# A two-layer graph network: the first layer's edges counted and ranked by source as well, then summed in pairs of tiles; node tiles of 128 instead of 125

## The chip, the cores and the metric

The kernel runs on one core of a Trainium2 chip, in one launch. The metric is the device time of that core in microseconds, median of the runs shown. Its engines are TensorE (PE in the rows; PEld is its weight load), VectorE (DVE), ScalarE (ACT), GpSimd (POOL, which issues the indirect transfers here) and SyncE (SP, which issues most plain transfers); the DMA engines move the data.

## The reference, cut to what matters

There are N = 12500 nodes and E = 212500 edges (src, dst), sorted by dst. A node has D = 160 numbers: 64 scalars and 32 vectors of 3.

```python
# first layer: the receiving node of an edge is src, the giving one is dst
xj0, xj1 = split(node_features[dst])
e0, e1 = edge_attr4[:, 3:4], edge_attr4[:, None, :3]
m0 = (xj0 e0 wm000 + I3 * <xj1, e1> wm110) / sqrt(96)      # 64 scalars
m1 = (xj0 e1 wm011 + xj1 e0 wm101) / sqrt(96)              # 32 vectors
msgs = merge(m0 + xj0 lm0 / 8, m1 + xj1 lm1 / sqrt(32))
agg = segment_sum(msgs, src, N)
# node stage: bilinear products of node_features and agg, 64x64x64 and 32x32 paths
x = node_features + node_features + merge(u0 + ud0, u1 + ud1)
x = layernorm(x)
# second layer: a gated convolution; weights of an edge come from edge_attr16 by a
# two-layer network, messages are summed by dst; then linear maps, a norm and the output
```

## The kernel before

All engines run their own instruction streams over a series of stages and meet through semaphores.

**Node maps.** 50 pairs of 125-node tiles. VectorE regroups x (`rearrange_x`), TensorE transposes and multiplies (`transpose_a`, `products`), ScalarE copies the result, POOL's queue stores it to `prodtab`, rows of DP = 544 words (2176 bytes): the maps of the node that an edge needs, before they are scaled by the edge's four attributes. SP clears the two accumulation tables `acc0` meanwhile.

**Counting.** `count_tiles` (line 699) compares the bucket (dst // 128) of 32 x 128 edges with all 98 bucket numbers on VectorE, 52 times; `count_buckets` adds the hits up on TensorE. A tally makes from them how many 256-row slots each bucket needs (`lastrow`, `keep`, `carry`).

**First layer's edges**, 208 steps of RING = 8 tiles of 128 edges. POOL (`edge_traffic`, lines 487 to 518) gathers 128 rows of `prodtab` by dst for a tile (line 494) and later adds the tile's 128 message rows into one of two tables by an accumulating scatter (line 504). VectorE builds the messages (`edges_b`, lines 798 to 803) and finds edges of one tile that have the same src (`match_tile`, lines 629 and 632), TensorE adds those into one row, ScalarE copies the sums out. In the same steps the edges are ranked by dst for the second layer: `find_buckets` (line 755) compares, `rank_tiles` forms running counts on TensorE, and `rank_half` (lines 768 to 777) adds a carry, multiplies by the hits and reduces, four tiles at a time. The result, `recrow`, is the row at which the record of an edge will stand.

**Node stage**, NT = 100 tiles of 125 nodes. SP loads x and the two partial sums (`load_c`), VectorE adds them (`prepare`), and all engines form the products (`scalar_products`, `products_dve` line 845, `half_products`). In 98 of the tiles POOL also scatters 17 x 128 records of 22 words to `rectab` (`place_records`, line 552): attributes, dst within its bucket, src.

**Layer-1 maps**, then the **second layer's edges** in 928 pairs of 128-row blocks: SP loads the records of two pairs, POOL gathers two blocks of `ftab` (line 579), VectorE makes a 128 x 128 selection (`of_node`, line 967) and the messages, ScalarE scales by direction (line 1469), TensorE multiplies selection and message, VectorE adds the running total of the bucket (`add_pair`), SP stores it to `acctab`. Pairs of a bucket are neighbours, so that the last row of a bucket holds its sum. With these inputs 878 pairs hold edges and 50 none. **Finish**: POOL copies a column of `lastrow` (line 596) and gathers the sums (line 601).

`looped` peels the first turn of a loop; `wait` leaves out waits for nothing.

Of the kernel before, what the change touches and what calls it, by code (L numbers as in the profile page):

```python
# [23 lines left out]
P = 128  # L24
# [7 lines left out]
NT = N // NP  # L32
# [3 lines left out]
DP = D + D + 3 * S0 + V0  # L36
GD, GA = range(0, 2), range(2, 8)
MAPS = 1 + D
ACC0 = 2
CLEARS0 = ACC0 * (NU + 1)  # L40
# [6 lines left out]
RW = 22  # L47
DF = 3 * 96
DM = D + DF + 1
SC = 17  # L50
NS = 98
TS = NS * SC
# [3 lines left out]
BLANKS = 16 * (QUADS // 4 + 1)  # L56
assert (P - 1) * FULL + TS <= E and T <= TS
assert NT * NP == N and NU * PAIR == N and NU % 2 == 0 and T * P >= E
# [5 lines left out]
def program(nc, x, src, dst, attr16, attr4, nvec, wm000, wm011, wm101, wm110, lm0, lm1,  # L64
# [4 lines left out]
    with ctx:  # L69
# [13 lines left out]
        normed = dram("normed", [N, D])  # L83
# [4 lines left out]
        acc0 = [dram(f"acc0_{c}", [ROWS, D]) for c in range(ACC0)]  # L88
# [4 lines left out]
        trash = sb("trash", [P, 1])  # L93
        trash_i = sb("trash_i", [P, 1], i32)
# [9 lines left out]
        W1 = sb("W1", [96, 96 + 96 + 3 * S0])  # L104
# [18 lines left out]
        lastrow = sb("lastrow", [P, NB], i32)  # L123


        xin = sb("xin", [NP, 4, D])
        xc = sb("xc", [NP, 4, D])
        xT = sb("xT", [P, 2, 2 * NP])
        nv = sb("nv", [NP, 4])
        nout = sb("nout", [NP, 2, 2 * DP])  # L130
# [4 lines left out]
        zzT = sb("zzT", [P, 4, 4 * NP])  # L135
        linear = sb("linear", [NP, D])
        scalarT = sb("scalarT", [S0, NP])
# [8 lines left out]
        pT = zzT[0:96, 0:2, :]  # L146
# [4 lines left out]
        def room(memory, offset, words):  # L151
            return memory[:, offset:offset + words]

        src_f = room(shared, 0, T + RING)
        dst_i = room(shared, 1672, T + RING).bitcast(i32)
        parts = room(shared, 3344, 1024).rearrange("p (s d) -> p s d", s=2)
        sums = room(shared, 4368, RING * D).rearrange("p (j d) -> p j d", j=RING)
        same = room(shared, 5648, 2 * P).rearrange("p (s d) -> p s d", s=2)
        junk = room(shared, 5904, P)
        carry = room(shared, 6032, NB)  # L160
        hits = sb("hits", [P, 2, HALF + 1, NB], bf16)
        ranked = sb("ranked", [P, HALF, NB])

        zzs = room(shared, 0, 2 * 1024).rearrange("p (s u v) -> p s u v", s=2, u=V0)
        agg = room(shared, 2048, 2 * ACC0 * D).rearrange("p (s d) -> p s d", s=2)
# [11 lines left out]

        gathered0 = arena[:, 0:RING * DP].rearrange("p (j d) -> p j d", j=RING)
        gidx = sb("gidx", [P, RING], i32)
        sidx = sb("sidx", [P, RING], i32)  # L180
        keyc = sb("keyc", [P, RING])
        shc = sb("shc", [P, RING * 4])
        toff = sb("toff", [P, RING])
        prev = sb("prev", [P, RING])
        moved = sb("moved", [P, RING])
        place = sb("place", [P, RING])
        first = sb("first", [P, 8])
# [15 lines left out]

        weight = [ctx.enter_context(nc.psum_tensor(f"weight{i}", [P, 2, 512], f32)) for i in range(2)]
# [14 lines left out]
        stage_b = dict(gath=sems("b_gath", RING), used=sem("b_used"), key=sem("b_key"), kT=sem("b_kT"), same=sem("b_same"),  # L219
                       parts=sem("b_parts"), sum=sem("b_sum"), out=sem("b_out"), sidx=sem("b_sidx"), tmp=sem("b_tmp"))  # L220
        cleared0 = sem("cleared0")
        settled0 = sems("settled0_", ACC0)
        n_hot, n_counted, n_cnt, n_own, n_first, n_keep, n_carry = (sem("n_hot"), sem("n_counted"), sem("n_cnt"), sem("n_own"),
                                                                   sem("n_first"), sem("n_keep"), sem("n_carry"))
        n_blank, n_hits, n_rank, n_sum, n_chosen, n_place, n_row = (sem("n_blank"), sem("n_hits"), sem("n_rank"), sem("n_sum"),
                                                                    sem("n_chosen"), sem("n_place"), sem("n_row"))
# [25 lines left out]

        def wait_adds(eng, s, adds):

            wait(eng, s, 16 * adds)
# [27 lines left out]
        def rows(tensor, n):  # L283
            return tensor[bass.ds(n * NP, NP), :]
# [5 lines left out]
        def blocks3(t, c0, w):  # L290
# [10 lines left out]
        loads_a += [(b, wm110.rearrange("u a w -> u (a w)")) for b in blocks3(W1, 192, 64)]  # L301
# [5 lines left out]
            (src_i[:, 0:FULL], src[0:P * FULL].rearrange("(p t) -> p t", p=P)),  # L307
            (dst_i[:, 0:FULL], dst[0:P * FULL].rearrange("(p t) -> p t", p=P)),
            (src_i[0:TAIL, FULL:FULL + 1], src[P * FULL:E].rearrange("(p t) -> p t", t=1)),
            (dst_i[0:TAIL, FULL:FULL + 1], dst[P * FULL:E].rearrange("(p t) -> p t", t=1)),  # L310
# [39 lines left out]
        def load_pair(eng, table, n, s, landed):  # L350

            eng.dma_start(xin[:, 2 * s:2 * s + 2, :].rearrange("p b d -> p (b d)"), pair_rows(table, n)).then_inc(landed, 16)
            eng.dma_start(nv[:, 2 * s:2 * s + 2], pair_rows(nvec, n)).then_inc(landed, 16)
# [6 lines left out]
        def clear_spare(eng, acc, cleared):  # L360
            for c, a in enumerate(acc):
                eng.dma_start(a[N:ROWS, :], zeros[:, 0:a.shape[1]]).then_inc(cleared, 16)

        def quad_rows(q):

            return rectab[bass.ds(q * (4 * P), 4 * P), :].rearrange("(a p r) w -> p a (r w)", p=P, r=2)

# [8 lines left out]
        def _(sp):  # L376
            sp.wait_ge(w_zero, 1)
            for to, frm in loads_a:
                sp.dma_start(to, frm).then_inc(w_a, 16)


            def clear0(n):
                for c, a in enumerate(acc0):
                    sp.dma_start(pair_rows(a, n), zeros[0:NP, 0:2 * D]).then_inc(cleared0, 16)

            node_loads(sp, NU, a_xc,
                       lambda n, s: sp.dma_start(xin[:, 2 * s:2 * s + 2, :].rearrange("p b d -> p (b d)"),
                                                 pair_rows(x, n)).then_inc(a_in[s], 16), clear0)
            clear_spare(sp, acc0, cleared0)
# [4 lines left out]


            for c in range(ACC0):
                sp.wait_ge(settled0[c], 16 * (T // ACC0))

            sp.wait_ge(n_row, STEPS + 2)

            def load_c(n, b):
                sp.dma_start(xin[:, b, :], rows(x, n)).then_inc(c_in[b], 16)
                for c in range(ACC0):
                    sp.dma_start(agg[0:NP, b, c * D:(c + 1) * D], rows(acc0[c], n)).then_inc(c_in[b], 16)
# [7 lines left out]
            with sp.Fori(0, NS // 2 - 1) as h:  # L412
                for b in range(2):
                    sp.wait_ge(c_prep, 2 * h + b + 1)
                    load_c(2 * h + b + 2, b)
                    sp.wait_ge(c_recA, 2 * h + b + 1)
                    load_attrs(2 * h + b + 2, b)
            for b in range(2):
                sp.wait_ge(c_prep, NS - 2 + b + 1)
                load_c(NS + b, b)  # L420
            sp.wait_ge(c_at[1], 16 * (NS // 2))
            sp.dma_start(attrs[0:TAIL, 1, FULL - (NS - 1) * SC, :], attr16[P * FULL:E, :]).then_inc(c_at[1], 16)


            for b in range(2):
                sp.wait_ge(c_st[b], 16 * (NT // 2))

# [1105 lines left out]
```

## Time and profile before

| what | value |
|---|---|
| median of the runs, us | 11376.61 |
| lowest and highest run, us | 11363.29 and 11378.42 |
| profiled execution: its own time, us | 11327.63 |
| profiled execution: its span, us | 11326.0 |
| busy: PE, DVE, ACT, POOL, us | 9443.0, 8688.5, 4335.3, 8154.9 |
| mean granted TensorE clock, share of full | 0.799 |
| DMA: packets, MB | 944904, 1321.81 |

The span is the profiled execution from its first instruction to its last. Busy times overlap between engines. A granted clock of 1 is TensorE at 2.4 GHz; 0.5 is 1.2 GHz.

### The profile page before, as it was taken

What the parts mean: (1) busy time and instruction counts of PE and PEld (TensorE: products, weight loads), DVE (VectorE), ACT (ScalarE), POOL (GpSimd) and SP (SyncE); (2) the same over time, 40 slices, a digit from 0 to 9 for tenths busy, and PEclk for the clock granted to TensorE, in tenths of its full rate; (3) what the DMA queues carried; (4) which work ended last, traced back from release to release, by engine and by line L of the source; (5) the groups of instructions that cost most, each with busy time, mean ns of one, the idle gap of its engine ahead of it and who ended that gap; (6) DMA issues with size and microseconds to landing.
All of it is one profiled execution on the core that took longest, in us unless ns stands there. A gap on an engine that the chain in (4) does not pass through costs nothing. (4 is left out here: it accounts for less than half of the span.)

```text
span 11326.0 us, 204311 instructions
## 1 busy us (share of the span) xinstructions
PE 9443.0 (83%) x46445; PEld 6944.5 (61%) x46445; DVE 8688.5 (77%) x27690; ACT 4335.3 (38%) x15456; POOL 8154.9 (72%) x7158
## 2 busy tenths in 40 slices
PE   8677888788888788787878888888879999999977
PEld 4377777777777777777766566565654444444435
DVE  0866666666666666666679999999958999999966
ACT  3000000000000000000027777777725777777742
POOL 0188888888888888888867777777735777777743
PEclk9966666666666666666669999999968999999989
DMA  6455655555555555555541111111126878887894
GB/s 183 122 113 113 113 113 112 113 112 112 112 111 113 112 111 112 112 112 111 112 86 27 26 27 27 26 27 27 26 81 182 216 216 216 216 216 216 216 135 133
DMA packets 944904, 1321.81 MB, mean 117 GB/s; under 512 B 275637, under 2 KB 762879, under 8 KB 944741
## 3 DMA queue, kind: packets, MB, share of 16 engines
q0 software_dynamic: 535008, 964.86, 42.9%
q1 hardware_dynamic: 389827, 341.33, 9.5%
q10 hardware_dynamic: 20034, 15.22, 0.5%
q8 instruction: 13, 0.21, 0.0%
q14 instruction: 22, 0.18, 0.0%
HBM read 849.67 MB, written 471.16 MB: 117 GB/s over the span
## 5 line engine op out<-in xcount | busy, mean ns | idle before, releaser
L1065 PE MATMUL weight<-shared 128*128 128x64 f32 (+2 forms) x16640 | 3606.9, 391 | 1058.8 <-issue 798.2
L1065 PEld LDWEIGHTS weight<-shared 128*128 128x128 f32 x16640 | 3319.7, 288 | 1296.1 <-issue 1147.1
L504 POOL DMA_INDIRECT acc<-shared,sidx x1664 | 2690.6, 1617 | 520.5 <-issue 485.7
L1313 ACT ACTIVATE shared<-weight 128x160 f32<-128x160 f32 x1664 | 504.3, 303 | 5025.1 <-PE weight L1065 5018.5
L552 POOL DMA_INDIRECT rectab<-shared x1666 | 1872.5, 1124 | 545.3 <-issue 507.6
L579 POOL DMA_INDIRECT arena<-ftab,zz x1856 | 1760.9, 949 | 687.0 <-issue 534.7
L494 POOL DMA_INDIRECT arena<-prodtab,gidx x1664 | 1646.0, 989 | 681.4 <-issue 426.9
L798 DVE SCALAR_TENSOR_TENSOR shared<-arena,shc 128x160 f32<-128x160 f32 x1664 | 642.2, 386 | 1605.1 <-DMA arena<-prodtab,gidx 1605.1
L1469 ACT ACTIVATE arena<-arena,zz 128x96 f32<-128x96 f32 x5568 | 1638.7, 363 | 483.8 <-DMA arena<-ftab,zz 474.6
L1065 PE MATMUL bank<-arena,zs 128*128 128x449 f32 x3712 | 1606.5, 555 | 17.6 <-DVE arena L980 17.6
L1065 PE MATMUL bank<-zzT,WU 128*64 128x125 f32 x8000 | 1110.4, 282 | 433.7 <-ACT zzT L1313 376.2
L1065 PEld LDWEIGHTS bank<-zzT,WU 128*64 128x64 f32 x8000 | 870.2, 140 | 639.6 <-ACT zzT L1313 505.9
L1406 ACT ACTIVATE zs<-shared,xc 125x64 f32<-125x64 f32 x4800 | 1206.8, 341 | 17.3 <-DVE shared L838 17.3
L1065 PEld LDWEIGHTS bank<-arena,zs 128*128 128x128 f32 x3712 | 637.8, 191 | 396.8 <-issue 352.9
L980 DVE TENSOR_TENSOR arena<-arena,weight 128x576 f32<-128x576 f32 x928 | 692.8, 747 | 23.6 <-ACT arena L1469 22.6
L873 DVE TENSOR_REDUCE shared<-arena 125x48 f32<-125x3072 f32 x200 | 670.6, 3353 | 21.2
L1313 ACT ACTIVATE zzT<-bank 128x500 f32<-128x500 f32 x1000 | 574.7, 575 | 258.5 <-PE bank L1172 257.6
L1065 PEld LDWEIGHTS weight<-WF,zs 64*128 64x128 f32 x3712 | 283.3, 187 | 616.1 <-issue 616.1
L1003 DVE SCALAR_TENSOR_TENSOR zs<-zs,zz,bank 128x449 f32<-128x449 f32 x928 | 626.3, 675 | 30.8 <-PE bank L1065 29.4
L629 DVE SCALAR_TENSOR_TENSOR shared<-weight,keyc,before 128x128 f32<-128x128 f32 x1664 | 573.3, 345 | 65.3 <-issue 65.3
L800 DVE TENSOR_TENSOR shared<-arena,shc 128x192 f32<-128x192 f32 x1664 | 584.6, 351 | 0.0
L632 DVE TENSOR_SCALAR shared<-weight,keyc 128x128 f32<-128x128 f32 x1664 | 576.2, 346 | 0.3 <-PE weight L1065 0.3
(194 smaller groups left out, 13027.7 us busy)
## 6 DMA issues: line engine op xcount, KB each, us to landing
acctab<-zs SPq DMA_DIRECT2D x928, 224.5 KB
arena<-ftab,zz POOLq DMA_INDIRECT x1856
rectab<-shared POOLq DMA_INDIRECT x1666
arena<-prodtab,gidx POOLq DMA_INDIRECT x1664, 3.5
acc<-shared,sidx POOLq DMA_INDIRECT x1664, 3.5
prodtab<-nout POOLq DMA_DIRECT2D x50, 531.2 KB, 7.4
rectab<-zeros SPq DMA_DIRECT2D x116, 176.0 KB
zz<-rectab SPq DMA_DIRECT2D x464, 44.0 KB
```

Source lines behind the costliest of these rows:

```text
L494: pool.indirect_dma_start(gathered[:, j, :], None, table, bass.IndirectOffsetOnAxis(ap=gidx[:, j:j + 1].bitcast(u32), axis=0)).then_inc(S[ ...
L504: pool.indirect_dma_start(acc[j % n], bass.IndirectOffsetOnAxis(ap=sidx[:, j:j + 1].bitcast(u32), axis=0), sums[:, j, 0:width], None, comp ...
L552: pool.indirect_dma_start(rectab, bass.IndirectOffsetOnAxis(ap=rows_i[:, b, t:t + 1].bitcast(u32), axis=0), recs[:, b, t, :], None).then_i ...
L579: pool.indirect_dma_start(gathered1[:, slot_j, :], None, ftab, bass.IndirectOffsetOnAxis(ap=rec[:, k, 2 * (p % 2) + j, 20:21].bitcast(u32) ...
L798: nc.vector.scalar_tensor_tensor(out=p2[:, 0:D], in0=g[:, D:2 * D], scalar=e0, in1=g[:, 0:D], op0=ALU.mult, op1=ALU.add)
L873: nc.vector.tensor_reduce(r1[0:NP, b, :].rearrange("p (k w) -> p k w", k=3)[:, :, of_w], zv[:, :, of_w, :], AX.X, ALU.add).then_inc(c_red, 1)
L980: nc.vector.tensor_tensor(message[:, r, :, D:D + DF].rearrange("p j (k u) -> p j k u", k=3), directed[:, r, :, :, :], weight[r][:, :, 96:1 ...
L1003: nc.vector.scalar_tensor_tensor(out=total[:, p % 4, :], in0=total[:, (p - 1) % 4, :], scalar=keeps[:, p:p + 1], in1=bank[6 + p % 2][:, 0: ...
L1065: return nc.tensor.matmul(o, a, c, start=start, stop=stop)
L1313: return nc.scalar.activation(o, a, ACT.Copy)
L1406: last = nc.scalar.activation(zs[0:NP, S0 * u:S0 * (u + 1)], ac[0:NP, b, 0:S0], ACT.Copy, scale=xc[:, b, u:u + 1])
L1469: last = nc.scalar.activation(directed[:, r, j, k, :], gathered1[:, slot_j, 96 * k:96 * (k + 1)], ACT.Copy, scale=rec[:, p // 2, 2 * r + j ...
```

## The change

The accumulating scatters, the matching inside tiles and the `acc0` tables are gone. The first layer gets the structure of the second:

1. The keys are loaded first, and both orders are counted: by src (`bkt1`) and by dst (`bkt`), 2 x 52 `count_tiles` and two tallies.
2. A **ranking pass** of 208 steps ranks all edges in both orders. In each step VectorE does four `find_buckets` comparisons and two `rank_half` for both orders, ScalarE copies four attributes an edge, and POOL scatters eight times 128 records of R1 = 8 words (attributes, dst, src within its bucket) to `rectab1` (`place_records1`). The node maps, now with rows of DP = 448 words (1792 bytes), are made in this pass, two pairs of tiles every eight steps, and stored from SP's queue.
3. A **pair pass** of 928 pairs: POOL gathers two blocks of `prodtab` by the dst in the record, VectorE selects by src and scales (`messages0`), ScalarE makes the three vector-by-scalar parts (`dots`), TensorE sums 192 columns (`sums_b`), VectorE carries the total (`add_pair0`), SP stores it to `acctab1` (192 words a row: 32 of them are inner products that the node stage multiplies by `wm110`).
4. The **node stage** has NB = 98 tiles of 128 nodes, each with its 17 record scatters. POOL gathers the sums of the tile after next (`gather_sums`: copy, wait, gather) ahead of a tile's scatters; TensorE multiplies the 32 inner products by `WD` (`dot_transpose`, `dot_map`), ScalarE copies between them, and `prepare` adds that.

Layer-1 maps, the second layer and the finish are as before. The core of the diff:

```diff
-DP = D + D + 3 * S0 + V0
+DP = D + D + V0 + 3 * V0
+R1 = 8
+DA = D + V0
+DG = DA + 3 * V0 + 2 * V0
-NS = 98
-TS = NS * SC
+TS = NB * SC
...
-            pool.wait_ge(w_ready, 2)
+            pool.wait_ge(n_blank1, BLANKS1)
+            def place_records1(i, s):
+                pool.wait_ge(g_recA, i + 1)
+                pool.wait_ge(g_recD, i + 1)
+                for t in range(RING):
+                    plain(pool)
+                    pool.indirect_dma_start(rectab1, bass.IndirectOffsetOnAxis(ap=rows1[:, s, t:t + 1].bitcast(u32), axis=0),
+                                            recs1[:, s, t, :], None).then_inc(g_scat[s], 16)
+            with pool.Fori(0, STEPS // 2) as h:
+                for s in range(2):
+                    place_records1(2 * h + s, s)
             for s in range(2):
                 pool.wait_ge(a_st[s], 16 * (NU // 2))
-            edge_traffic(pool, stage_b, prodtab, gathered0, acc0, settled0, cleared0, CLEARS0)
+            def gathers0(i):
+                for p in range(2 * BODY):
+                    u, k = 2 * BODY * i + p, p // 2
+                    if p % 2 == 0:
+                        pool.wait_ge(b_rec[k], 16 * (i + 1))
+                    wait(pool, b_parts, u - 3)
+                    wait(pool, b_dots, u - 3)
+                    for j in range(2):
+                        slot_j = (2 * p + j) % 8
+                        plain(pool)
+                        pool.indirect_dma_start(gathered0[:, slot_j, :], None, prodtab,
+                                                bass.IndirectOffsetOnAxis(ap=rec0[:, k, 2 * (p % 2) + j, 4:5].bitcast(u32), axis=0)
+                                                ).then_inc(b_gath[slot_j], 16)
+            looped(pool, EB, gathers0)
             pool.wait_ge(n_blank, BLANKS)
-            def place_records(h):
+            for r in range(4):
+                pool.wait_ge(b_st[r], 16 * (SLOTS // 4))
+            def gather_sums(n, b):
+                nc.gpsimd.tensor_copy(cidx[:, b:b + 1], lastrow1[:, bass.ds(n, 1)]).then_inc(c_idx, 1)
+                pool.wait_ge(c_idx, n + 1)
+                plain(pool)
+                pool.indirect_dma_start(agg[:, b, :], None, acctab1,
+                                        bass.IndirectOffsetOnAxis(ap=cidx[:, b:b + 1].bitcast(u32), axis=0)
+                                        ).then_inc(c_agg[b], 16)
+            def place_records(h, ends=False):
                 for b in range(2):
                     n = 2 * h + b
+                    if not ends:
+                        pool.wait_ge(c_prep, n + 1)
+                        gather_sums(n + 2, b)
...
+            looped(dve, ST // 2, lambda h: count_tiles(bkt1, 0, h))
+            looped(dve, ST // 2, lambda h: count_tiles(bkt, ST, h))
...
+            def find_buckets(i, q):
+                m = 2 * i + q
+                for k, bucket in ((0, bkt1), (1, bkt)):
+                    wait(dve, g_rank[k], m - 1)
+                    wait(dve, g_chosen[k], m - 1)
+                    nc.vector.tensor_tensor(hits[k][:, q, 0:HALF, :],
+                                            bucket[:, bass.ds(i * RING + HALF * q, HALF)].unsqueeze(2).to_broadcast([P, HALF, NB]),
+                                            count[:, 0:NB].unsqueeze(1).to_broadcast([P, HALF, NB]), ALU.is_equal
+                                            ).then_inc(g_hits[k], 1)
+            def rank_half(i, q):
+                m = 2 * i + q
...
+                for k in range(2):
+                    dve.wait_ge(g_rank[k], m + 1)
+                    dve.wait_ge(g_carry[k], m + 1)
+                    wait(dve, g_place[k], m)
+                    nc.vector.tensor_tensor(ranked[:, k, :, :], of_all[k][:, 0:HALF, :],
+                                            carry[:, k, :].unsqueeze(1).to_broadcast([P, HALF, NB]), ALU.add).then_inc(g_sum[k], 1)
...
+                for k in range(2):
+                    nc.vector.tensor_tensor(ranked[:, k, :, :], ranked[:, k, :, :], hits[k][:, q, 0:HALF, :],
+                                            ALU.mult).then_inc(g_chosen[k], 1)
+                for k in range(2):
+                    dve.wait_ge(g_chosen[k], m + 1)
...
+                    nc.vector.tensor_reduce(place[:, k, HALF * q:HALF * (q + 1)], ranked[:, k, :, :], AX.X,
+                                            ALU.add).then_inc(g_place[k], 1)
...
+            def group(h, maps=True):
+                for c in range(8):
+                    i = 8 * h + c
+                    if maps and c % 4 == 0:
+                        rearrange_x(2 * h + c // 4, h, c // 4)
+                    find_buckets(i, 1)
+                    rank_half(i, 0)
+                    if not (isinstance(i, int) and i == STEPS - 1):
+                        find_buckets(i + 1, 0)
+                    rank_half(i, 1)
+                    record_rows(i, c % 2, 4 * h + c // 2)
...
+            def messages0(i, p):
...
+                for j in range(2):
+                    nc.vector.tensor_scalar(of_source[:, r, j, :], count[:, :], rec0[:, k, 2 * r + j, 5:6], None, ALU.is_equal)
+                for j in range(2):
+                    slot_j = (2 * p + j) % 8
+                    g, m, a4 = gathered0[:, slot_j, :], message0[:, r, j, :], rec0[:, k, 2 * r + j, 0:4]
+                    dve.wait_ge(b_gath[slot_j], 16 * (BODY // 2 * i + p // 4 + 1))
+                    nc.vector.scalar_tensor_tensor(out=m[:, 0:D], in0=g[:, D:2 * D], scalar=a4[:, 3:4], in1=g[:, 0:D],
+                                                   op0=ALU.mult, op1=ALU.add)
+                    last = nc.vector.tensor_tensor(m[:, DA:DA + 96].rearrange("p (k u) -> p k u", k=3),
+                                                   g[:, 2 * D:2 * D + V0].unsqueeze(1).to_broadcast([P, 3, V0]),
+                                                   a4[:, 0:3].unsqueeze(2).to_broadcast([P, 3, V0]), ALU.mult)
+                last.then_inc(b_parts, 1)
...
             def sums_b(i):
+                for p in range(2 * BODY):
+                    u, r, o = 2 * BODY * i + p, p % 2, bank[6 + p % 2]
+                    pe.wait_ge(b_parts, u + 1)
+                    pe.wait_ge(b_dots, u + 1)
+                    wait(pe, b_acc, u)
+                    for j in range(2):
+                        sel, m = of_source[:, r, j, :], message0[:, r, j, :]
+                        mm(o[:, 0:DA], sel, m[:, 0:DA], start=j == 0, stop=False)
+                        mm(o[:, S0:DA], sel, m[:, DA:DA + P], start=False, stop=False)
+                        done = mm(o[:, D:DA], sel, m[:, DA + P:DG], start=False, stop=j == 1)
+                    done.then_inc(b_sum, 1)
...
+                        act.wait_ge(b_gath[slot_j], 16 * (BODY // 2 * i + p // 4 + 1))
+                        for k, to in enumerate((D, DA + 96, DA + P)):
+                            last = nc.scalar.activation(message0[:, r, j, to:to + V0],
+                                                        gathered0[:, slot_j, 2 * D + V0 * (k + 1):2 * D + V0 * (k + 2)], ACT.Copy,
+                                                        scale=rec0[:, p // 2, 2 * r + j, k:k + 1])
```

## Rows read from the trace of the kernel before

**Rows 1.** Windows: us, length; busy us (instructions) PE, PEld, DVE, ACT, POOL; PEclk, DMA share, GB/s

```profile
0.00:323.00 323.00, 281.69 (x601) 135.93 (x602) 33.56 (x128) 106.38 (x452) 28.16 (x60) 1.00 0.63 187
323.00:510.00 187.00, 83.90 (x432) 40.62 (x432) 179.56 (x106) 0.00 (x0) 8.26 (x9) 0.97 0.35 114
510.00:5864.00 5354.00, 4282.48 (x20393) 3846.98 (x20393) 3565.64 (x16237) 504.31 (x1664) 4328.87 (x3320) 0.63 0.59 112
5864.00:8297.00 2433.00, 1980.40 (x13500) 1452.56 (x13500) 2279.46 (x2394) 1799.49 (x6497) 1872.49 (x1666) 0.97 0.12 27
8573.00:10800.00 2227.00, 2219.05 (x9196) 1097.86 (x9193) 2199.23 (x7118) 1714.92 (x6138) 1667.10 (x1758) 1.00 0.80 215
10800.00:11038.00 238.00, 161.73 (x535) 75.12 (x533) 141.11 (x421) 102.98 (x355) 94.97 (x101) 0.87 0.97 120
```

**Rows 2.** The page's costliest groups: POOL's transfers, busy us, mean ns, idle before

```profile
L504 POOL DMA_INDIRECT acc<-shared,sidx x1664 | 2690.6, 1617 | 520.5 <-issue 485.7
L552 POOL DMA_INDIRECT rectab<-shared x1666 | 1872.5, 1124 | 545.3 <-issue 507.6
L579 POOL DMA_INDIRECT arena<-ftab,zz x1856 | 1760.9, 949 | 687.0 <-issue 534.7
```

**Rows 3.** Timeline of one node tile: start, us, engine, line, idle before

```profile
8143.99 0.96 POOL L552 DMA_INDIRECT rectab<-shared  x1 [0.30 <-issue]
8144.33 3.35 DVE L845 TENSOR_TENSOR zz<-xc,shared 125x3072 f32<-125x3072 f32 x1
8145.25 3.26 POOL L552 DMA_INDIRECT rectab<-shared  x1 [0.31 <-issue]
```

**Rows 4.** Timeline of the counting: 19 instructions in one line

```profile
419.25 63.46 DVE L699 TENSOR_TENSOR zs<-bkt,count 128x3136 bf16<-128x3136 f32 x19
```

**Rows 5.** Timeline of the edge stage

```profile
5817.05 0.56 DVE L773 TENSOR_TENSOR ranked<-ranked,hits 128x392 f32<-128x392 f32 x1
5817.08 1.99 POOL L504 DMA_INDIRECT acc<-shared,sidx  x1 [0.30 <-issue]
5817.53 0.56 DVE L755 TENSOR_TENSOR hits<-bkt,count 128x392 bf16<-128x392 f32 x1
```

**Rows 6.** Groups by line and form, VectorE and ScalarE: busy us, mean ns

```profile
L772 DVE TENSOR_TENSOR shared<-bank,shared 128x98 f32<-128x98 f32 x416 | 104.1, 250 | 0.0
L967 DVE TENSOR_SCALAR zs<-count,zz 128x128 f32<-128x128 f32 x1856 | 455.4, 298 | 0.0
L798 DVE SCALAR_TENSOR_TENSOR shared<-arena,shc 128x160 f32<-128x160 f32 x1664 | 642.2, 386 | 1605.1 <-DMA arena<-prodtab,gidx 1605.1
L803 DVE TENSOR_TENSOR shared<-arena,shc 128x96 f32<-128x96 f32 x1664 | 418.8, 252 | 0.0
L1469 ACT ACTIVATE arena<-arena,zz 128x96 f32<-128x96 f32 x5568 | 1638.7, 363 | 483.8 <-DMA arena<-ftab,zz 474.6 <-issue 0.2
```

**Rows 7.** DMA of 100 us each: from 9000 (two rows), 10850 (two), 7000

```profile
q0 software_dynamic: 3788, 11.64, 51.9%
q1 hardware_dynamic: 10864, 9.84, 29.5%
...
q0 software_dynamic: 2103, 6.47, 83.8%
arena<-ftab,zz POOLq DMA_INDIRECT x45
...
q0 software_dynamic: 2250, 0.80, 4.7%
```

**Rows 8.** Timeline of the edge stage: ten weight loads at either clock

```profile
3001.86 1.24 PEld L1065 LDWEIGHTS weight<-shared 128*128 128x128 f32 x10 [0.95 <-issue]
3005.15 2.31 PEld L1065 LDWEIGHTS weight<-shared 128*128 128x128 f32 x10 [2.05 <-issue]
```

**Rows 9.** Timeline of the finish: POOL's index copy and its gather

```profile
11105.22 0.18 POOL L596 COPY fidx<-lastrow 128x2 int32 x1 [2.30 <-DVE gain L1015]
11106.22 0.97 POOL L601 DMA_INDIRECT arena<-acctab,fidx  x1 [0.81 <-POOL fidx L596]
```

More of the change, by code:

```diff
@@ new lines, in add_pair0, with totals0 @@
+            def add_pair0(i, p):
+                u = 2 * BODY * i + p
+                dve.wait_ge(b_sum, u + 1)
+                dve.wait_ge(b_acc, u + 1)
+                wait(dve, b_st[p % 4], 16 * (BODY // 2 * i + p // 4))
+                nc.vector.scalar_tensor_tensor(out=total0[:, p % 4, :], in0=total0[:, (p - 1) % 4, :], scalar=keeps0[:, p:p + 1],
+                                               in1=bank[6 + p % 2][:, 0:DA], op0=ALU.mult, op1=ALU.add).then_inc(b_acc, 1)
+            def totals0(i):
+                S = 2 * BODY
+                messages0(i, 0)
+                if not (isinstance(i, int) and i == 0):
+                    add_pair0(i - 1, S - 1)
+                    dve.wait_ge(b_acc, i * S + 1)
+                nc.vector.tensor_copy(keeps0[:, :], keep1[:, bass.ds(i * S, S)]).then_inc(b_keeps, 1)
+                for p in range(1, S):
+                    messages0(i, p)
+                    if p == 1:
+                        dve.wait_ge(b_keeps, i + 1)
+                    add_pair0(i, p - 1)
@@ L910, in node @@
                     products_dve(n + 1, h + b, 1 - b)
-                if not (isinstance(n, int) and n >= NS):
-                    stage_records(n, h, b)
+                stage_records(n, h, b)
             prepare(0, 0, 0)
@@ L1107, in _ @@
+            for k in range(2):
+                pe.wait_ge(n_first, k + 1)
+                wait(pe, n_kept, k)
+                for c in range(8):
+                    last = mm(bank[5 + c // 4][:, P * (c % 4):P * (c % 4 + 1)], first[:, k, c:c + 1].to_broadcast([P, P]),
+                              ident[:, :])
+                last.then_inc(n_keep, 1)
+            pe.wait_ge(n_kept, 2)
             pe.wait_ge(w_ready, 2)
             def rank_tiles(i, q):
-                pe.wait_ge(n_hits, 2 * i + q + 1)
@@ L1148, in _ @@
-            key_transposes(stage_b, 0, 0)
-            rank_tiles(0, 0)
-            looped(pe, STEPS, sums_b)
+                m = 2 * i + q
+                for k in range(2):
+                    pe.wait_ge(g_hits[k], m + 1)
+                    wait(pe, g_carry[k], m)
+                    of_all = bank[RANKS[k][q]][:, 0:5 * NB]
+                    nc.tensor.matmul(of_all, below[:, :], hits[k][:, q, :, :].rearrange("p t b -> p (t b)"), start=True, stop=False)
+                    for t in range(HALF):
+                        last = nc.tensor.matmul(of_all[:, NB * (t + 1):].rearrange("p (t b) -> p t b", b=NB), ones_b[:, :],
+                                                hits[k][:, q, t:t + 1, :].to_broadcast([P, HALF - t, NB]), start=False,
+                                                stop=t == HALF - 1)
+                    last.then_inc(g_rank[k], 1)
@@ L1360, in transposed_c, with dot_copy @@
+            looped(act, EB, dots)
+            def dot_copy(n):
+                act.wait_ge(c_dT, n + 1)
+                wait(act, c_dR, n)
+                copy(dotT[:, :], bank[7][0:V0, 256:256 + P]).then_inc(c_dTs, 1)
             def transposed_c(n, h, b):
```

772 lines of the change are left out of this document (367 added, 405 removed).

## Prediction, before the change was run

> **What bounds the kernel now.** I cut the span into its stages first, since the page's totals mix stages with different limits. [rows 1] give six of them: node maps (to 323 us), counting (to 510), the first layer's edges (to 5864), the node stage (to 8297), the second layer's edge pairs (8573 to 10800) and those of its pairs that hold no edge (to 11038). Layer-1 maps lie between, the finish behind; the change leaves both alone. The counting is VectorE's: 179.6 of 187 us. In the edge stage POOL has 3320 instructions in 5354 us: 3.22 us for each of 1664 tiles, 2.60 of it busy. The accumulating scatter is the dear one, a mean of 1617 ns, against 949 for a plain gather [rows 2]. The rest is the 0.30 us ahead of each instruction that [rows 3] show with the releaser "issue", time in which nothing in the profile is waited for. So POOL, one gather and one accumulating scatter per tile, sets that stage. The node stage is POOL's too: 17 record scatters a tile at 1.12 [rows 2] + 0.30 us, 24.2 us, against 2433/100 = 24.3 measured; VectorE has 2279 of the 2433 us there and is close behind. The second layer's pairs take 2227/879 = 2.53 us, which is two gathers of 0.949 + 0.30 = 2.50 us, with TensorE and VectorE 99% busy beside them.
>
> The stretches above say what each part is worth; the chain that ended last covers only the finish and says nothing of the parts that change.
>
> **Front.** Before, the edge stage starts at 510 us. After, node maps leave this stretch and counting is done twice. 19 counting instructions took 63.46 us, 3.34 each [rows 4]; 104 of them are 347 us. They start when the keys are in, some 28 us (an estimate, bounds 20 and 60). Two tallies of 12.5 us and about 4 us of weight scaling, what is left of the 187 us beside 52 x 3.34 = 174, end at 403; with the first step's ranking the first record scatter starts at about 413 us.
>
> **Ranking pass.** It has 208 steps. POOL issues eight plain scatters a step with 32-byte rows; the nearest row is the node stage's scatter of 88-byte rows, 0.96 us where nothing holds it [rows 3]. 8 x (0.96 + 0.30) = 10.1 us. [rows 3] also show what holds it: the scatter that starts at 8145.25 while VectorE's L845 (two inputs in SBUF) runs until 8147.68 takes 3.26 us, until 0.83 us past that end; and in [rows 5] a scatter that starts with L773 takes 1.99 us, against its mean of 1.617. So a POOL transfer that starts under such an instruction waits for it. The ranking pass has eight of them a step (four bucket comparisons, four products), back to back in four stretches of about 0.48 + 0.56 = 1.04 us. Below, they cost nothing; above, each stretch catches a start with 1.04/1.26 and holds it for half of itself, 4 x 0.43 = 1.7 us. I take 1.05, a little above the middle, because L845 delays one scatter in every node tile (17 x (1.124 - 0.96) = 2.8 us a tile), and arrive at 11.15 us a step: 2319 us, bounds 10.1 and 11.8 (2100 and 2450).
>
> The Trainium skill, "SBUF — State Buffer", section "Who interferes with whom", says that a VectorE instruction with two SBUF inputs contends with a GpSimd instruction that reads SBUF; the blocking in [rows 3] agrees (3.26 against 0.96 us). The same section holds that the generation of descriptors is not stalled by this instruction type; by that the step would be 10.1 us, the lower bound.
>
> VectorE is the cover here. Its sixteen instructions of 392 elements (eight of those two-input ones, four sums, four reductions) go at the 0.48 us from L773's start to L755's [rows 5], 7.7 us; four carries at no more than the 0.25 of the 98-element row in [rows 6], four small record copies of about 0.15: 9.3 us, under 11.15. TensorE's forty bf16 matmuls and the node maps (two pairs of tiles in eight steps, ScalarE's copies with them) lie beside that. SP's zero fills (58 and 116) and loads are issued ahead of the ranking, during 370 us of counting; node-map stores come every four steps. If that cover were gone the step would be VectorE's 9.3 plus what it waits for.
>
> Ranking therefore ends near 413 + 2319 + 5 = 2737 us.
>
> **Pair pass of the first layer.** 928 pairs, laid out as the second layer's are; the keys fill 878, 50 are blank. POOL: two gathers, 2.50 us. VectorE: two comparisons at up to 0.298, two L798-like at 0.386, two L803-like at 0.252 [rows 6], and one 192-wide addition of about 0.40: 2.27 us, with two inputs in SBUF in four of them, stretches of 0.64 us. They can hold a gather by nothing, or by half a stretch twice, 0.6. ScalarE: six activations of 32 elements, each below the 0.363 us of the 96-element one in [rows 6], under 2.2 us. DMA: 40 pairs of the second layer take 51.9% of 100 us for the gathers and 29.5% for the rest [rows 7], so 1.30 and 0.74 us a pair. Rows grow from 1152 to 1792 bytes, so 1.30 to 2.02; stores and records shrink from 246 to 114 KB a pair, 0.34: at most 2.36 us, just under POOL. TensorE: twelve loads a pair and as many passes; ten loads took 1.24 us at the full clock of 2.4 GHz and 2.31 at the lower one of 1.2 [rows 8], so 1.5 us or 2.8, and some 1.7 or 3.3 with the wide passes and hand-overs. Held at the full clock (the second layer's granted mean is 1.00), POOL sets 2.50; with 0.20 for holds I take 2.70, bounds 2.50 and 3.1: 878 x 2.70 = 2371 us.
>
> Blank pairs: before, 238 us for 50.5 pairs, 4.71 each, at a DMA share of 0.97; q0's 83.8% with 45 gathers in 100 us [rows 7] is 3.72 us a pair against 1.30 in used ones, every row being the same one. With 1792 bytes it stays 3.72 or grows to 5.79, plus 0.34: 4.1 to 6.1. I take 5.8, near the one by bytes: 290 us. The pass: 2371 + 290 + 10 to fill it = 2671, ending at 5408. Before, the node stage starts at 5864: 456 us gained.
>
> **Node stage.** POOL is the bound and gets another gather a tile, with an index copy ahead of it. [rows 9] show that pair: copy of 0.18 us, 0.81 of waiting for it, gather of 0.97; with the 0.30 ahead, 2.26 us. Queued behind it on POOL are the 17 scatters, and for them the record buffers. 98 tiles x (24.2 + 2.26) = 2593, plus the 61 that the stage has around 98 x 24.2 before, minus some 14 since two tiles without records fall away at the end: 2640 against 2433, 207 lost. If VectorE were the bound the two tiles fewer would be a gain; at 2279/100 = 22.8 us a tile it is covered by POOL's 26.5. Bounds: 160 if part of the wait overlaps, 400 if the wait on the sums comes late.
>
> Sum: -456 + 207 = -249 us; layer-1 maps, second layer and finish cost nothing more, their code and tables being the same. The profiled execution's 11326.0 becomes 11077. That execution took 11327.63 us, 49 under the median of the runs, 11376.61; the same difference from the median gives 11127, rounded to **11125**.
>
> **Rivals.**
> TensorE at 1.2 GHz bounds the pair pass. For it: a mean granted clock of 0.63 in the edge stage, though TensorE was 80% busy there. Against: 1.00 in the second layer's pairs and 0.97 in the node stage, and at 3.3 us a pair TensorE would be always busy. It decides above 2.70 us a pair: 878 x 0.6 = +527, 11650, slower. 12%.
> The DMA engines bound the pair pass: 2.36 of 2.70 us leaves 13%, and blank rows inside used pairs repeat one row. Then 3.0 us a pair and 6.1 or more for blanks, +280, 11405. For it, the share of 0.80 with the smaller rows; against, in that stage POOL still runs at 2.53. 10%.
> VectorE or its holding of POOL bounds the ranking: 12.7 us a step when the two wait for each other, +320, 11445, slower by a little. For it, L845; against, the edge stage's mean of 1617 ns, which includes its own such instructions. 10%.
> Better: nothing holds POOL. Steps of 10.1 to 10.4, pairs of 2.52, nodes a little under 26.4: -155, -160 and -30 us, 10780. 13%. By the rule on descriptors of the Trainium skill's page "SBUF — State Buffer" only the steps would fall to 10.1, and the time to 10910.
> The remaining 55% are my forecast, 10900 to 11300.
>
> The Trainium skill, "DMA: Bandwidth & Descriptors", Specifications, says transfers under 512 bytes are read, modified and written, which speaks against 32-byte records. The 88-byte scatters of the node stage hold the queue at 4.7% of the engines [rows 7], 0.07 us for each of 70, and twice that would still be hidden under POOL's 1.26, so the sum would stay.
>
> **How the numbers follow.** A measurement of this kernel can tell about 0.2%, 23 us, from no change. The first rival is slower, 0.12. The second and third spread over 11330 to 11500: of their 0.20, 0.07 slower, 0.04 the same, 0.09 faster. With the better case and the forecast that is faster 0.77, same 0.04, slower 0.19. The forecast alone has the range 10900 to 11300. The whole range reaches from the better case's 10780, most of which it holds, to the DMA's and VectorE's, and leaves out the first rival and a little below: 10800 to 11500.
>
> **What would show it.** The first record scatter near 413 us; 11.1 us a step with POOL unbroken; scatters of more than 1.2 us only under VectorE's two-input instructions; 2.70 us a pair with a granted clock near 1.00 and no idle POOL beyond 0.30; blanks of 5 to 6 us; 26.5 us a node tile; nothing moved behind the node stage. A clock of 0.6 in the pair pass, or POOL waiting there for sums, would make it wrong, and so would a ranking step over 12 us.

## The result, and the profile after

The changed kernel takes 10789.74 us, median of four runs (10781.25 to 10799.36), against 11376.17 of the kernel before: a ratio of 0.9486, 95% interval 0.9472 to 0.95. That is 586 us less, where 250 were forecast, and 10 us below the range. The direction was as forecast; the size was not. The profiled execution has a span of 10779.6 us.

Windows of the changed kernel, columns as in [rows 1]: the front, the ranking pass, the pair pass in used pairs, its blank pairs, the node stage, then (two left out) the second layer's blank pairs up to their last gather.

```profile
0.00:410.00 410.00, 171.14 (x894) 83.47 (x894) 387.95 (x261) 1.66 (x4) 1.37 (x10) 0.97 0.26 89
410.00:2719.00 2309.00, 1223.26 (x4730) 628.71 (x4730) 1837.20 (x5079) 141.57 (x706) 1778.60 (x1664) 0.56 0.08 16
2719.00:4958.00 2239.00, 1732.45 (x10507) 1673.63 (x10508) 1596.95 (x6245) 1290.28 (x5262) 1703.88 (x1757) 0.87 0.80 221
4958.00:5143.00 185.00, 135.76 (x606) 132.07 (x605) 92.38 (x355) 72.85 (x298) 95.72 (x100) 0.61 0.90 151
5143.00:7770.00 2627.00, 2197.80 (x13585) 1602.19 (x13583) 2250.39 (x2383) 1809.60 (x6486) 1994.34 (x1866) 0.88 0.10 23
...
10253.00:10470.00 217.00, 157.17 (x524) 72.99 (x522) 133.56 (x403) 99.85 (x343) 94.95 (x100) 0.85 1.01 123
```

The ranking pass and the pair pass replace the edge stage of [rows 1]: 2309 + 2239 + 185 us in place of 5354. In spans the front is 100 us shorter and the edges 621, the node stage 194 longer, and the rest 19 shorter: 546 us. POOL has 1664 scatters in the first, 208 x 8, so a step is 11.08 us; in the second 1756 gathers for 878 pairs, 2.55 us each. The 50 blank pairs are at 3.7 us each, those of the second layer at 217/50 = 4.3.

POOL's transfers of the changed kernel, busy and mean as in [rows 2]: L552 is the ranking pass's scatter, L573 the pair pass's gather, L588 the gather of sums and L602 the scatter of the node stage.

```profile
L552 POOL DMA_INDIRECT rectab<-shared x1664 | 1778.6, 1069 | 934.3 <-issue 471.9 <-DVE shared L814 408.5 <-ACT shared L1387 54.0
L573 POOL DMA_INDIRECT arena<-prodtab,zz x1856 | 1799.6, 970 | 625.9 <-issue 503.0 <-ACT arena L1445 91.6 <-DVE arena L862 19.8
L588 POOL DMA_INDIRECT shared<-acctab,cidx x98 | 101.5, 1036 | 84.7 <-POOL cidx L585 82.1 <-DVE shared L920 2.6
L602 POOL DMA_INDIRECT rectab<-shared x1666 | 1869.9, 1122 | 533.4 <-issue 505.2 <-DVE shared L920 25.4 <-DVE shared L900 2.4
```

The 408.5 us ahead of L552 are nearly all the front, waited for once; the rest of its idle time is 526 us for 1664, the usual 0.30 to 0.32. The accumulating scatter of 1617 ns in [rows 2] is gone.

And the same four with shortest, median and longest duration in ns, and the start of the first and the last:

```profile
L552 POOL DMA_INDIRECT rectab<-shared x1664: 952/958/2678, 410.5 to 2714.3; - x185
L573 POOL DMA_INDIRECT arena<-prodtab,zz x1856: 940/946/1317, 2719.2 to 5139.9; - x186
L588 POOL DMA_INDIRECT shared<-acctab,cidx x98: 975/1002/3865, 5155.3 to 7698.5; - x98
L602 POOL DMA_INDIRECT rectab<-shared x1666: 954/958/3915, 5191.5 to 7766.5; - x186
```

A scatter of 32-byte rows has the median of one of 88-byte rows, 958 ns. Call a hold the time by which VectorE makes a transfer late. The median is free of holds, and the distance of the mean to it is their price: 0.111 us for each ranking scatter (185 us in all), 0.024 for each gather (45 us), 0.164 for each node-stage scatter.

A stretch of the ranking pass, timeline, shows one hold:

```profile
1502.12 0.56 DVE L765 TENSOR_TENSOR hits<-bkt,count 128x392 bf16<-128x392 f32 x1
1502.22 1.30 POOL L552 DMA_INDIRECT rectab<-shared  x1 [0.30 <-issue]
...
1503.82 0.96 POOL L552 DMA_INDIRECT rectab<-shared  x1 [0.30 <-issue]
...
1503.88 1.04 DVE L784 TENSOR_TENSOR shared<-shared,hits 128x392 f32<-128x392 f32 x2
```

The first scatter starts inside the comparison L765 (both inputs in SBUF) and ends at 1503.52, 0.84 us after it, as in [rows 3]. The second starts 0.06 us ahead of the products L784 and is not held at all. So a scatter that starts ahead of such an instruction goes through (182 of the 183 that start in the 0.1 us ahead of one are not late), and one that starts under it is late by what is left of it less about 0.12 us. Two of these instructions mostly stand back to back, and then it is not always the first that counts: of the pass's 263 scatters that start under the first of two, 128 end 0.83 us after the first and 133 as much after the second, late by up to 0.82 us. Of the 185 us of holds the products (L784) have 121 and the comparisons 61.

### The profile page after: what moved, and what is told of

Same layout as the page of the kernel before. It is cut to its first block and busy times, and to the rows that moved or that the text cites. A ratio compares the mean times of both kernels' runs of the same rounds, so it can differ in the third digit from the quotient of the medians.

```text
span 10779.6 us, 195463 instructions
## 1 busy us (share of the span) xinstructions
PE 8267.7 (77%) x41804; PEld 5582.6 (52%) x41804; DVE 8788.4 (82%) x23127; ACT 5228.7 (49%) x19590; POOL 7493.9 (70%) x7495
## 5 line engine op out<-in xcount | busy, mean ns | idle before, releaser
L1126 PE MATMUL bank<-arena,zs 128*128 128x192 f32 (+3 forms) x14848 | 3480.3, 386 | 614.6 <-DVE arena L862 546.9
L1126 PEld LDWEIGHTS bank<-arena,zs 128*128 128x128 f32 x14848 | 2449.3, 217 | 1057.3 <-DVE arena L862 650.3
L552 POOL DMA_INDIRECT rectab<-shared x1664 | 1778.6, 1069 | 934.3 <-issue 471.9
L602 POOL DMA_INDIRECT rectab<-shared x1666 | 1869.9, 1122 | 533.4 <-issue 505.2
L573 POOL DMA_INDIRECT arena<-prodtab,zz x1856 | 1799.6, 970 | 625.9 <-issue 503.0
L1445 ACT ACTIVATE arena<-arena,zz 128x32 f32<-128x32 f32 x5568 | 1365.6, 311 | 1088.5 <-DMA arena<-prodtab,zz 868.6
L1126 PE MATMUL bank<-zzT,WU 128*64 128x128 f32 x7840 | 1198.2, 302 | 92.9 <-ACT zzT L1387 92.3
L1506 ACT ACTIVATE zs<-shared,xc 128x64 f32<-128x64 f32 x4704 | 1181.2, 338 | 1.8 <-DVE shared L900 1.8
L860 DVE SCALAR_TENSOR_TENSOR arena<-arena,zz 128x160 f32<-128x160 f32 x1856 | 712.6, 384 | 505.2 <-DMA arena<-prodtab,zz 490.2
L935 DVE TENSOR_REDUCE shared<-arena 128x48 f32<-128x3072 f32 x196 | 657.2, 3353 | 20.2
L1165 PE MATMUL bank<-hits,ones_b 128*128 128x392 bf16 x2496 | 597.6, 389 | 0.0
## 6 DMA issues: line engine op xcount, KB each, us to landing
acctab<-zs SPq DMA_DIRECT2D x928, 224.5 KB
```

Of the source, the lines that this page charges most:

```text
L552: pool.indirect_dma_start(rectab1, bass.IndirectOffsetOnAxis(ap=rows1[:, s, t:t + 1].bitcast(u32), axis=0), recs1[:, s, t, :], None).then_ ...
L573: pool.indirect_dma_start(gathered0[:, slot_j, :], None, prodtab, bass.IndirectOffsetOnAxis(ap=rec0[:, k, 2 * (p % 2) + j, 4:5].bitcast(u3 ...
L602: pool.indirect_dma_start(rectab, bass.IndirectOffsetOnAxis(ap=rows_i[:, b, t:t + 1].bitcast(u32), axis=0), recs[:, b, t, :], None).then_i ...
L860: nc.vector.scalar_tensor_tensor(out=m[:, 0:D], in0=g[:, D:2 * D], scalar=a4[:, 3:4], in1=g[:, 0:D], op0=ALU.mult, op1=ALU.add)
L935: nc.vector.tensor_reduce(r1[0:P, b, :].rearrange("p (k w) -> p k w", k=3)[:, :, of_w], zv[:, :, of_w, :], AX.X, ALU.add).then_inc(c_red, 1)
L1126: return nc.tensor.matmul(o, a, c, start=start, stop=stop)
```

## The experiments

All are edits of the changed kernel, and all but the last have one time each; the stages are compared by the starts of POOL's first and last transfers, which agree between the kernels to a few microseconds in the two stages of scatters where nothing was edited (the ranking pass: 2303.8 us in the changed kernel, 2304.8 when it ran again, 2305.6 with wide rows; the node stage: 2575.0, 2578.3, 2580.4). The pair pass varies by more: 2420.7 us, and 2442.8 when it ran again. The repetition:

> The changed kernel itself, beside the others of this group: within 0.3% of 10790 us.

It took 10780.48 us.

**Blank rows that name different rows.**

```diff
-                             zeros[:, 0:32 * R1]).then_inc(n_blank1, 16)
+                             blank1).then_inc(n_blank1, 16)
-                             zeros[:, :]).then_inc(n_blank, 16)
+                             blank).then_inc(n_blank, 16)
...
+            nc.gpsimd.iota(blank1.bitcast(i32).rearrange("p (r w) -> p r w", w=R1)[:, :, 4], [[1, 32]], base=0,
+                           channel_multiplier=32).then_inc(w_spread, 1)
+            nc.gpsimd.iota(blank.bitcast(i32).rearrange("p (r w) -> p r w", w=RW)[:, :, 20], [[1, 16]], base=0,
+                           channel_multiplier=16).then_inc(w_spread, 1)
```

> Records that no edge fills name rows 0 to 4095 (0 to 2047 in the second layer) in turn instead of all row 0; nothing else changes. Theory: reading one row over and over sets the price of blank pairs. They fall from 3.76 to about 2.55 us in the first layer's pair pass (50 x 1.2 = 60 us less) and from 4.7 to about 2.55 in the second layer (50 x 2.1 = 108 us less): some 10610 to 10630 us in all. Rival: the bytes and the stores set it; both tails stay within 0.2 us a pair and the time within 20 us of 10790.

It took 10632.26 us. Windows of this kernel that hold 50 pairs each, the first layer's and the second layer's blank ones:

```profile
4966.00:5096.00 130.00, 100.31 (x607) 97.06 (x608) 92.66 (x362) 74.49 (x305) 97.75 (x100) 0.87 0.80 220
10204.00:10332.00 128.00, 127.82 (x528) 62.97 (x528) 127.08 (x414) 100.12 (x354) 94.62 (x100) 1.00 0.79 216
```

Each has 100 gathers of POOL, so 2.6 us a pair, where the windows above give 3.7 and 4.3: a blank pair now costs what a used one does. From the first blank gather to the end of the last the first layer loses 55 us and the second 89, where 60 and 108 were expected, and the time is 2 us above the expected ones. The granted clock there comes back with it, from 0.61 to 0.87. Bytes and stores are as before, so reading one row of memory over and over was the whole extra price.

**Sums left in PSUM.**

```diff
-                    nc.vector.tensor_tensor(ranked[:, k, :, :], of_all[k][:, 0:HALF, :],
+                    nc.vector.tensor_tensor(of_all[k][:, 0:HALF, :], of_all[k][:, 0:HALF, :],
...
-                    nc.vector.tensor_tensor(ranked[:, k, :, :], ranked[:, k, :, :], hits[k][:, q, 0:HALF, :],
+                    nc.vector.tensor_tensor(ranked[:, k, :, :], of_all[k][:, 0:HALF, :], hits[k][:, q, 0:HALF, :],
...
+                    wait(pe, g_chosen[k], m - 1)
```

> In the ranking pass the sum of running count and carry is written back to its PSUM bank, so that the product with the hits has one input in PSUM and one in SBUF instead of two in SBUF. Theory: a record scatter is held only by a VectorE instruction with both inputs in SBUF; the 357 scatters that start under the product lose their 0.35 us, 124 us together, some of which comes back under the comparisons: the step falls from 11.08 to 10.5 to 10.7 us, 80 to 125 us less in all. Rival: the step is set by VectorE and its two record buffers, the holds are filled idle time: within 20 us of 10790.

TensorE now waits for the product before it fills that bank again. It took 10674.54 us. Its ranking scatters:

```profile
L552 POOL DMA_INDIRECT rectab<-shared x1664 | 1663.7, 1000 | 934.3 <-issue 471.2 <-DVE shared L814 409.2 <-ACT shared L1388 53.9
L552 POOL DMA_INDIRECT rectab<-shared x1664: 953/959/2684, 411.0 to 2599.4; - x185
```

The mean falls from 1069 to 1000 ns, the idle time ahead stays at 934.3, and the pass from 2303.8 to 2188.4 us: 115 us, all of it POOL's busy time. The product does the same work in the same 0.56 us, only with one input in another memory. That holds lengthen POOL's step by their whole size, and that two inputs in SBUF make them, is shown. What is left (mean 1000 against 959) starts under the comparisons: 67 us, and none under the products.

**The node stage's product in three.**

```diff
-                nc.vector.tensor_tensor(z, xc[:, b, S0:D].rearrange("p (k u) -> p k u", k=3).unsqueeze(3).to_broadcast([P, 3, V0, V0]),
...
+                for k in range(3):
+                    of_k = slice(S0 + V0 * k, S0 + V0 * (k + 1))
+                    nc.vector.tensor_tensor(z[:, k, :, :], xc[:, b, of_k].unsqueeze(2).to_broadcast([P, V0, V0]),
+                                            ac[0:P, b, of_k].unsqueeze(1).to_broadcast([P, V0, V0]), ALU.mult).then_inc(c_zz, 1)
+                    dve.wait_ge(c_zz, 4 * n + k + 1)
...
```

> The node stage's 3072-element product with two inputs in SBUF is split into three of 1024, each waited for before the next. Theory: a scatter that starts under it waits for the end of that one instruction, so 2.7 us a tile become about 0.9 (two scatters, each held for under half of 1.1 us): a node tile falls from 26.3 to about 24.5 us, 150 to 180 us less in all. Rival: a run of such instructions holds the scatter to its end, or VectorE (22.6 us busy a tile) sets the stage: less than 40 us.

It took 10707.05 us. Its scatters and gathers of the node stage:

```profile
L602 POOL DMA_INDIRECT rectab<-shared x1666 | 1681.9, 1010 | 589.3 <-issue 558.3 <-DVE shared L921 28.0 <-DVE shared L900 3.1
L588 POOL DMA_INDIRECT shared<-acctab,cidx x98 | 120.7, 1232 | 84.2 <-POOL cidx L585 84.2
```

The scatters lose 188 us of hold (mean 1122 to 1010), as expected and a little more, but the stage only 90, where 150 to 180 were expected: first to last scatter 2575.0 to 2485.4 us. The gathers' mean rises from 1036 to 1232 ns (19 us), the index copies take 24 us more, and the scatters' idle time grows by 56: in about every second tile POOL waits 1.4 us for the records, which VectorE stages behind its products. The longest scatter falls from 3.915 to 1.783 us, so a hold ends with the one instruction when the next waits for it. About half of the gain goes back. VectorE, busy 2247 of 2485 us and waiting for TensorE's results (L930) for 148 more, is the likely next bound; no run isolates it.

**The index copied early.**

```diff
...
                     for t in range(SC):
+                        if t == SC // 2 and b < copies:
+                            pool.wait_ge(c_prep, n + 2)
+                            copy_index(n + 3, 1 - b)
...
```

> In the node stage POOL copies the index of the sums half a tile ahead of their gather, so that the gather finds it ready. Theory: the added gather costs 2.0 us a tile, 0.8 of which is the wait for the copy; the tile falls from 26.3 to 25.5, 98 x 0.8 = 79 us less. Rival: the scatters are late for another reason (VectorE, the record buffers) and the 0.8 us only move: within 20 us of 10790.

It took 10754.98 us. Rows as before:

```profile
L607 POOL DMA_INDIRECT rectab<-shared x1666 | 1886.2, 1132 | 522.5 <-issue 481.9 <-DVE shared L929 25.4 <-POOL cidx L585 14.3
L590 POOL DMA_INDIRECT shared<-acctab,cidx x98 | 99.2, 1012 | 31.4 <-issue 28.9 <-POOL cidx L585 2.4
```

The 82 us of waiting for the copy are gone, but 29 come back as the ordinary gap ahead of each gather, the scatters' holds grow by 16, and the copy, now in the middle of VectorE's work, takes 0.42 instead of 0.21 us, 20 more; the scatters' idle time falls by 11. The stage is 30 us shorter, not 79: the expectation missed, and neither theory names these terms.

**Half of the records** (with spread blank rows). Half of the edges are left out of the first layer's sums.

```diff
...
-                for t in range(RING):
+                for t in range(0, RING, 2):
...
```

> With the spread blank rows, and with only every other tile's records scattered in the ranking pass (so half of the edges are left out of the first layer's sums). Theory: POOL sets the ranking step and VectorE follows at the 9.3 us of the prediction: the step falls from 11.08 to between 9.0 and 9.6 us, 310 to 430 us less in that pass; the rest of the kernel is as with spread blank rows. Rival: hand-overs between VectorE and TensorE or the two record buffers already set a step of 10.5 us or more: under 120 us less.

It took 10329.71 us. Its ranking scatters:

```profile
L563 POOL DMA_INDIRECT rectab<-shared x832: 952/961/2427, 410.9 to 2407.0; - x167
```

A step takes 1996.1/831 x 4 = 9.61 us, 308 us less for the pass, just outside the 9.0 to 9.6 and the 310 to 430 that were expected. POOL is now busy for 898 of 1996 us and VectorE for 1835, 8.8 a step; VectorE also waits about 3 us here and there where x is regrouped. So the next pace is VectorE's with its waits, 0.3 above the prediction's 9.3, and it was POOL that set the step of 11.08, with VectorE 1.5 us behind.

**Wider rows.**

```diff
-DP = D + D + V0 + 3 * V0
+DP = D + D + V0 + 3 * V0 + 96
...
```

> Rows of the first layer's table get 96 words that nobody reads, 2176 bytes instead of 1792, so a pair gathers 557 instead of 459 KB. Theory: the DMA engines spend 1.30 us a pair for 1152-byte rows and 1.62 for 1792, so 1.8 for 2176, and 2.2 with the rest: a used pair stays at 2.55 us, the whole within 25 us of 10790. Rival, as the prediction had it: the time goes by bytes, 2.45 + 0.34 = 2.8 us a pair, and the pair pass is 215 us longer.

It took 10776.67 us; the pair pass has 2.55 us a used pair. The gather queue in 100 us from 4000, in the changed kernel and then in this one:

```profile
q0 software_dynamic: 5025, 18.03, 64.6%
```

```profile
q0 software_dynamic: 6251, 21.77, 74.0%
```

With 80 and 79 gathers in it, that is 1.62 and 1.87 us a pair, beside 1.30 in [rows 7]: 89% more bytes than the second layer's rows cost 44% more time of the engines. They are near 90% busy, all queues together, and still not the bound. The blank pairs, with 21% more bytes of the one row than in the changed kernel, took 3.7 us here as well: from 4965.5 us to the last gather at 5149.7.

**All four edits together.**

> Blank rows spread, sums in PSUM, the product in three and the index copied early, together. Theory: the first two lie in stages of their own and add up, 149 + 115 us; the other two share the node stage, whose tile goes from 26.3 to about 24.8 us, since VectorE with its waits for TensorE is next there, 100 to 150 us: 10380 to 10430 us in all. Rival: the node stage gives their full 3.3 us a tile, 10200 us; or it gives no more than the split alone, 10450.

It took 10424.43 us, median of five (10410.24 to 10430.07); against the kernel before of the same group, 11368.41, a ratio of 0.9174, interval 0.9161 to 0.9186. It beats both kernels. Its scatters in the ranking pass (L563) and the node stage (L618), then two of POOL's transfers at the turn of a tile:

```profile
L563 POOL DMA_INDIRECT rectab<-shared x1664: 952/958/2688, 410.9 to 2599.6; - x185
L618 POOL DMA_INDIRECT rectab<-shared x1666: 954/958/1781, 5022.3 to 7508.0; - x186
...
6012.34 0.98 POOL L601 DMA_INDIRECT shared<-acctab,cidx  x1 [0.30 <-issue]
6016.04 0.98 POOL L618 DMA_INDIRECT rectab<-shared  x1 [2.72 <-issue]
```

The ranking pass keeps its 115 us and a blank pair takes 2.6 us in the first layer and 2.5 in the second. The node stage takes 2485.7 us, what the split alone gave (2485.4): POOL now waits 1.4 to 2.7 us at the start of nearly every tile, and VectorE is busy for 90% of the stage and waits for TensorE in much of the rest. The time lies in the theory's range, but its gain in the node stage was the rival's: the early copy adds nothing there.

## Why the prediction was wrong

In spans the forecast was 11077 and the profile has 10779.6, 297 us less; the remaining 38 us of the miss of 335 come from the last step of the sum, below. The two largest parts are terms of the pair pass that were mis-sized: the holds on used pairs, 132 us, and the blank pairs, 105. The bounds were 10800 to 11500, and the lower one left out the 10780 of the prediction's own better case.

**Front and ranking: 18 us less than forecast.** The first scatter starts at 410.5 us (forecast 413); a step is 11.08 us (11.15); the first gather of the pair pass is at 2719.2 (2737). The hold was taken as 1.05 us a step and is 0.111 x 8 = 0.89. Leaving sums in PSUM and halving the records show the two assumptions behind it: holds lengthen the step, VectorE covers at 9.6. The prediction took two instructions back to back as one hold; that is what about half of the starts under the first one show. The Trainium skill's rule in "SBUF — State Buffer", "Who interferes with whom", that a VectorE instruction with two SBUF inputs contends with a GpSimd instruction that reads SBUF, agrees with the 115 us that moving one input gave. Its inference that descriptor generation would not be stalled does not carry over to the whole transfer here: the trace holds scatters by up to 0.8 us under L784.

**Used pairs: the step that failed first.** The prediction put 0.20 us of holds on 2.50 and took 2.70. The rows give 2 x (0.946 + 0.30) and 2 x 0.024 of hold, 2.54, and the window 2.55: 132 us over 878 pairs. The mechanism was right and the size of the hold term wrong: 0.05 us a pair. Its upper bound priced a hold as half of a 0.64 us stretch, twice a pair. Two gathers under L860, from the timeline:

```profile
3500.74 0.39 DVE L860 SCALAR_TENSOR_TENSOR arena<-arena,zz 128x160 f32<-128x160 f32 x1 [0.85 <-DMA arena<-prodtab,zz]
3500.86 1.09 POOL L573 DMA_INDIRECT arena<-prodtab,zz  x1 [0.30 <-issue]
...
3503.23 0.38 DVE L860 SCALAR_TENSOR_TENSOR arena<-arena,zz 128x160 f32<-128x160 f32 x1
3503.50 0.95 POOL L573 DMA_INDIRECT arena<-prodtab,zz  x1 [0.30 <-issue]
```

The first has 0.27 us of L860 ahead of it and is 0.14 late, the second has 0.11 and is not late at all. Of the 1856 gathers 551 start under L860 and 110 under L862; those under L860 are 0.065 us late on average, 36 of the 45 us of holds. In the ranking pass the instructions are 0.56 us long, so a start under one loses more.

**Blank pairs: the second.** The prediction scaled 3.72 us by bytes and took 5.8 a pair, 290 us; measured are 3.7 and 185, so 105 us. In 80 us from 5060 the gather queue of the changed kernel shows, with 42 gathers in it:

```profile
q0 software_dynamic: 2717, 9.75, 82.6%
```

That is 3.15 us a pair, less than the 3.72 of [rows 7] with the smaller rows. The experiment with different rows says that the extra is the one row, and the wide rows that bytes are the wrong measure, for the blank pairs and even where rows differ. The bound at 4.1 was itself too high, and the 10 us put down for filling the pass do not show. (The 238 us of [rows 1] behind the 4.71 a pair end 21 us after the start of the last gather, at 11016.7; that kernel's blank pairs took 4.4.)

**Node stage: the term was nearly right.** 2640 us up to the layer-1 maps were forecast; from 5143 to the second layer's first gather are 2888 us, against 2640 + 276, 28 less: 13 in the node stage (2627) and 15 in the layer-1 maps (261). A tile is 26.45 us, the median from gather to gather, against 26.5. That the added gather costs what [rows 9] say holds, but the reading of it as a price of POOL alone was too simple: taking 0.8 us of waiting away gave 0.3, as other terms of POOL grew, and taking 1.9 us of hold away gave 0.9, as POOL then waits for the records.

**Second layer and finish.** 4 us less than before; forecast unchanged.

**The median.** The difference was added to the median of the runs, 11376.61, as if the changed kernel's profile would lie 49 us under its median too. It lies 8 us under (10781.25 against 10789.74). Another run of the kernel before gave 11312.84 us beside the first four experiments, and nine runs beside the others 11351.76 to 11399.04, while the changed kernel gave 10780.48 again. By and large its slower runs have the lower granted clock: 0.805 at 11312.84 us, 0.796 at 11351.76, 0.787 at 11399.04. What makes it vary more is open.

**The rivals.** TensorE did run below the full clock in the pair pass, 0.87 on average, and did not bind it. The DMA engines did not bind it with wider rows either. VectorE did not bound the ranking: with half of the records the step falls to 9.61 us. The case in which nothing holds POOL has 10780, close to the measured time, and that is mostly luck: pairs near its 2.52 came, but its steps of 10.1 to 10.4 did not, and the blank pairs' 105 us and the median's 38 stand in their place.

Open: why a blank pair cost more in the second layer (4.3 us, 4.0 when it ran again) than in the first (3.7) with smaller rows; its stores are larger, 224.5 against 96 KB, but that was not tried.

## What to carry to other kernels

Where POOL issues the transfers, count its instructions by the fixed price that the trace shows and then look, instruction by instruction, for VectorE's long instructions with two inputs in SBUF: an input that already lies in PSUM can stay there, and a long instruction can be cut into several that wait for each other. Padding records that all name row 0 are not free: give them different rows. When a stage's bound is taken down, read how far behind the next engine is before adding gains up.

## What was not expected of the hardware

A gather of 128 rows that are all the same row costs the queue more than one of 128 different rows: 3.7 and 4.3 us a pair against 2.6, and the difference vanishes when only the row numbers change. The engines' time per row grew by 24% from 1152 to 1792 bytes and by 44% to 2176, the first of these in a stage with other traffic beside it. In the ranking pass a scatter that starts just ahead of a VectorE instruction with two inputs in SBUF is not late; a late one ends 0.83 us after the instruction that it started under, or after the next of its kind. A scatter of 32-byte rows took POOL 0.958 us, as one of 88-byte rows did.
